# Weighted sums two steps at a time, the head gate in portions, and the input in one load

## What was changed

In the tokenizer the host lays each image out as the 128 partitions hold it, edge included, and one transfer loads it. In the expert attention there are four probability buffers instead of three; at every fourth tile TensorE makes the weighted sums of two steps. The table of small jobs is rewritten: all stand at even tiles, and the head gate's matmuls, all at tile 22 of the last head before, are cut into three portions at tiles 18, 20 and 22. The final norm begins ahead of another job of GpSimd, the last products are made in place, and the rows of maxima share a tile with the transposed features, which makes room for the fourth buffer.

```diff
-                        for hh in range(2):
-                            rows = slice(64 * hh, 64 * hh + 64)
-                            sp.dma_start(xs[u][rows, 0:NP, :, :].rearrange("c m s v -> c m (s v)"),
-                                         xr[bass.ds(b, 1), hh].rearrange("a c m f -> (a c) m f")
-                                         ).then_inc(x_in[u], 16)
-
-                            edge = x[bass.ds(b, 1), :, T - 1, :].rearrange("a c v -> (a c) v")
-                            sp.dma_start(xs[u][rows, NP, :, :],
-                                         edge.unsqueeze(1).to_broadcast([C, 4, V])).then_inc(x_in[u], 16)
+                        sp.dma_start(xs[u][:, :, :, :].rearrange("p m s v -> p (m s v)"),
+                                     x[bass.ds(b, 1)].rearrange("a p f -> (a p) f")).then_inc(x_in[u], 16)
...
-SLOT_ITEMS = {1: ("m", 1), 3: ("r", 1), 17: ("r", 0), 19: ("m", 0)}
-EXTRA_ITEMS = {(0, 0): ("v", 0), (0, 4): ("v", 1), (1, 5): ("x", 0), (1, 7): ("x", 1), (1, 9): ("q", 0),
-               (1, 11): ("q", 1), (1, 13): ("k", 0), (1, 15): ("k", 1), (1, 18): ("fxT", 0), (1, 21): ("s", 0),
-               (1, 23): ("s", 1), (2, 5): ("q", 2), (2, 7): ("q", 3), (2, 18): ("f1", 0), (2, 20): ("f1", 1),
-               (3, 2): ("f2", 0), (3, 18): ("foT", 0), (3, 22): ("fg", 0)}
+SLOT_ITEMS = {2: ("m", 1), 4: ("r", 1), 12: ("r", 0), 14: ("m", 0)}
+EXTRA_ITEMS = {(0, 0): ("v", 0), (0, 6): ("v", 1), (1, 6): ("x", 0), (1, 8): ("x", 1), (1, 10): ("q", 0),
+               (1, 16): ("q", 1), (1, 18): ("fxT", 0), (1, 20): ("k", 0), (1, 22): ("k", 1), (2, 0): ("s", 0),
+               (2, 6): ("s", 1), (2, 8): ("q", 2), (2, 10): ("q", 3), (2, 16): ("f1", 0), (2, 18): ("f1", 1),
+               (2, 22): ("f2", 0), (3, 16): ("foT", 0), (3, 18): ("fg", 0), (3, 20): ("fg", 1), (3, 22): ("fg", 2)}
 GATE_AT = (12, 13, 14, 15, 18, 19)
-MIXED_AT, OUT_AT = (0, 1, 4, 5), (6, 7, 9, 10)
+MIXED_AT, OUT_AT = (0, 1, 4, 5), (1, 2, 5, 6)
+FG_TILES = ((0, 1, 2), (3, 4, 5), (6, 7))
...
-    probs = st.sb("probs", [P, 3, NE, 512])
+    probs = st.sb("probs", [P, 4, NE, 512])
...
-                    wait(pe, "foT_sb", b + 1)
-                    for t in range(NT):
+                    if j == 0:
+                        wait(pe, "foT_sb", b + 1)
+                    for t in FG_TILES[j]:
                         last = nc.tensor.matmul(ps_m[:, NH * t:NH * t + NH], fT[:, P * t:P * t + P],
                                                 tw.fw("fgate"), start=True, stop=True)
-                    last.then_inc(s["fg_mm"], 1)
+                    if j == 2:
+                        last.then_inc(s["fg_mm"], 1)
...
-                        if p % 2 == 0:
+                        if p % 4 == 0:
                             if p > 0:
...
+                                values(g, n, p // 2 - 2)
                                 values(g, n, p // 2 - 1)
                             elif not (first and n == 0):
+                                values(g - 1, (n - 1) % NH, NSTEP - 2)
                                 values(g - 1, (n - 1) % NH, NSTEP - 1)
...
                 if j == 0:
-                    wait(act, "pv_mm", NSTEP * g + step - 2)
-                nc.scalar.activation(probs[:, step % 3, 2 * j:2 * j + 2, 0:w], ring[(2 * p) % 3][:, :, 0:w], ACT.Exp,
+                    wait(act, "pv_mm", NSTEP * g + step - 3)
+                nc.scalar.activation(probs[:, step % 4, 2 * j:2 * j + 2, 0:w], ring[(2 * p) % 3][:, :, 0:w], ACT.Exp,
                                      scale=float(DH) ** 0.5).then_inc(s["s2_exp"], 1)
...
                     if n == 3 and not first:
                         add_mixed(b - 1)
+                        norm_center(heads(y), 2 * (b - 1) + 1)
                     if head_before:
                         gate_products(g - 1, (n - 1) % NH)
                     if n == 0 and not last:
                         normalise(b + 1)
                     if n == 3 and not first:
-                        norm_out(b - 1)
+                        norm_scale(y, "fn_g", "fn_b", 2 * (b - 1) + 1)
...
+def by_quarter(x):
+
+    padded = np.concatenate([x, np.repeat(x[:, :, T - 1:, :], STRIDE, axis=2)], axis=2)
+    blocks = padded.reshape(B, C, NP + 1, 2, 4, V).transpose(0, 3, 1, 2, 4, 5)
+    return np.ascontiguousarray(blocks).reshape(B, P, (NP + 1) * 4 * V)
```

More of the change, by code:

```diff
@@ L202, in tokens @@
         emb_mm, emb_sb, tr_mm, h_out = st.steps("emb_mm emb_sb tr_mm h_out")
-        xr = x.rearrange("b c (m h s) v -> b h c m (s v)", h=2, s=4)
         with nc.Block() as block:
@@ L261, in _ @@
                     for u in range(U):
-                        pe.wait_ge(x_in[u], (i + 1) * 64)
+                        pe.wait_ge(x_in[u], (i + 1) * 16)
                         embed(i * U + u, u)
@@ L1311 @@
 NTILE = 2 * NSTEP
-assert len(QUERY_STEPS) == NSTEP and NTILE % 3 == 0 and NSTEP % 3 == 0
-SLOT_ITEMS = {1: ("m", 1), 3: ("r", 1), 17: ("r", 0), 19: ("m", 0)}
-EXTRA_ITEMS = {(0, 0): ("v", 0), (0, 4): ("v", 1), (1, 5): ("x", 0), (1, 7): ("x", 1), (1, 9): ("q", 0),
[3 rows of a table removed]
+assert len(QUERY_STEPS) == NSTEP and NTILE % 3 == 0 and NSTEP % 4 == 0
+SLOT_ITEMS = {2: ("m", 1), 4: ("r", 1), 12: ("r", 0), 14: ("m", 0)}
+EXTRA_ITEMS = {(0, 0): ("v", 0), (0, 6): ("v", 1), (1, 6): ("x", 0), (1, 8): ("x", 1), (1, 10): ("q", 0),
[3 rows of a table added]
 GATE_AT = (12, 13, 14, 15, 18, 19)
-MIXED_AT, OUT_AT = (0, 1, 4, 5), (6, 7, 9, 10)
+MIXED_AT, OUT_AT = (0, 1, 4, 5), (1, 2, 5, 6)
+FG_TILES = ((0, 1, 2), (3, 4, 5), (6, 7))
 TAIL_KINDS = ("fxT", "f1", "f2", "foT", "fg")
@@ L1463, in causal_heads @@
     sees = st.sb("sees", [64, S], BF16)
-    m_rows = st.sb("m_rows", [NE, 2, 512], F32R)
     live = [st.sb(f"live{n}", [P, S], BF16) for n in range(NH)]
@@ L1485, in causal_heads @@
     y = st.sb("y", [P, NT, D])
-    fT = st.sb("fT", [64, S])
+    fT_m = st.sb("fT_m", [64 + NE, S])
+    fT = fT_m[0:64, :]
+    m_rows = fT_m[64:64 + NE, :].bitcast(F32R).rearrange("p (a k) -> p a k", k=512)
     hx = st.sb("hx", [65, S])
@@ L1489, in causal_heads @@
     fz = st.sb("fz", [P, 2, NT])
-    o = st.sb("o", [P, NT, D])
     ring = [st.ps(f"ring{i}", [P, 2, 512]) for i in range(3)]
@@ L1544, in read @@
             wait(engine, "foT_sb", b)
-        elif kind == "fg":
+        elif kind == "fg" and j == 2:
             wait(engine, "fg_sub", b)
@@ L1588, in results @@
                 wait(sp, "z_add", b + 1)
-                sp.dma_start(out[bass.ds(b, 1)].rearrange("a (t p) f -> p (a t) f", p=P), o[:, :, :]
+                sp.dma_start(out[bass.ds(b, 1)].rearrange("a (t p) f -> p (a t) f", p=P), y[:, :, :]
                              ).then_inc(s["stored"], 16)
@@ L1666, in values @@
                     last = nc.tensor.matmul(ps_o[32 * e:32 * e + 32, q0 - 512 * c:512], v[:, kb, n, :],
-                                            probs[:, step % 3, e, 0:w], start=kb == 0, stop=step in (3, NSTEP - 1),
+                                            probs[:, step % 4, e, 0:w], start=kb == 0, stop=step in (3, NSTEP - 1),
                                             tile_position=(0, 32 * e))
@@ L1804, in body @@
                             query_tile(g + 1, (n + 1) % NH, p)
-                        if p % 2 == 0:
+                        if p % 4 == 0:
                             if p > 0:
-                                if n == 0 and p == 2:
+                                if n == 0 and p == 4:
                                     wait(pe, "v_sb", 2 * b + 1)
-                                if n == 0 and p == 18:
+                                if n == 0 and p == 12:
                                     wait(pe, "v_sb", 2 * b + 2)
+                                values(g, n, p // 2 - 2)
                                 values(g, n, p // 2 - 1)
                             elif not (first and n == 0):
+                                values(g - 1, (n - 1) % NH, NSTEP - 2)
                                 values(g - 1, (n - 1) % NH, NSTEP - 1)
@@ L1825, in _ @@
             g = NH * B - 1
+            values(g, NH - 1, NSTEP - 2)
             values(g, NH - 1, NSTEP - 1)
-            for item in [("r", 1), ("fxT", 0), ("f1", 0), ("f1", 1), ("f2", 0), ("foT", 0), ("fg", 0)]:
+            for item in [("r", 1), ("fxT", 0), ("f1", 0), ("f1", 1), ("f2", 0), ("foT", 0), ("fg", 0), ("fg", 1), ("fg", 2)]:
                 read(pe, *prev)
@@ L2065, in live_out @@
                 wait(dve, "f2_mm", b + 1)
-                wait(dve, "z_o", b)
+                wait(dve, "stored", 16 * b)
                 nc.vector.scalar_tensor_tensor(y[:, :, :].rearrange("p t f -> p (t f)"),
@@ L2149, in body @@
                                 norm_step(mixed, 2 * (b - 1), MIXED_AT.index(p))
-                            elif (n, p) == (2, 22):
+                            elif (n, p) == (2, 20):
                                 live_hidden(b - 1)
@@ L2213, in gate_residual, with norm_center @@
```

(19 more changed lines are left out.)

## The program it belongs to

```python
sx = jnp.einsum('bsh,ndh->bnsd', x, hl_w) + hl_b[None, :, None, :]
q = jnp.einsum('bnsd,neod->bneso', sx, wq)
k = jnp.einsum('bnsd,nod->bnso', sx, wk)
v = jnp.einsum('bnsd,nod->bnso', sx, wv)
scores = jnp.einsum('bnesd,bntd->bnest', q, k) * d ** 0.5 + causal
att = jax.nn.softmax(scores, axis=-1)
qkv = jnp.einsum('bnest,bntd->bnesd', att, v)
...
hn = layernorm(mixed + resid, ln_g, ln_b)
...
hx = jax.nn.relu(jnp.where(pm, 0.0, fx @ fc1_w.T + fc1_b))
hx = jnp.where(pm, 0.0, hx @ fc2_w.T + fc2_b)
hx = layernorm(hx + fx, fnorm_g, fnorm_b)
fout = hx.reshape(b, s, h)
fg = jax.nn.softmax(fout @ fgate_w.T, axis=-1)
return (fout.reshape(b, s, nh, d) * fg[..., None]).reshape(b, s, h)
```

## Where the time went without the edit

| what | before |
|---|---|
| median of three runs | 4388.75 us |
| profiled execution, its span | 4380.21 us, 4378.4 us |
| TensorE matmul busy | 3901.6 us (89%) |
| VectorE, ScalarE busy | 2588.3 us (59%), 2012.2 us (46%) |
| tokenizer, 41 to 212 us: TensorE busy, granted clock | 145.71 us, 0.95 |
| expert attention, 1680 to 4330 us: TensorE busy, granted clock | 2488.99 us, 0.89 |

### One profiled run, no edit

One profiled execution on the slowest core, in us unless ns is written; L12 is line 12 of the kernel. 1 busy time (PEld: TensorE's weight loads), 2 busy tenths in 40 slices (PEclk: granted clock), 3 DMA queues, 4 the chain that ended last, 5 costly groups with the idle time before them and its releaser, 6 DMA issues.

```text
span 4378.4 us, 79044 instructions
## 1 busy us (share of the span) xinstructions
PE 3901.6 (89%) x29564; PEld 2128.8 (49%) x29564; DVE 2588.3 (59%) x4042; ACT 2012.2 (46%) x2844; POOL 853.5 (19%) x792
## 2 busy tenths in 40 slices
PE   8767798859999967999999999999999999999994
PEld 4367444435555544445444544544544544544542
DVE  0155455544555436777676676676777676676661
ACT  0033344423333323665465555555566555564552
POOL 0023111110111110122222213213223213223214
PEclk9955799969999977998797898897999897997985
DMA  9900000000000002221121211212121211112110
GB/s 190 155 1 0 1 0 0 0 1 1 0 0 0 0 9 49 38 38 37 32 38 28 40 33 33 41 28 38 31 39 37 40 32 34 35 32 40 31 23 5
DMA packets 103990, 132.53 MB, mean 30 GB/s; under 512 B 47193, under 2 KB 80089, under 8 KB 103641
## 3 DMA queue, kind: packets, MB, share of 16 engines
q1 hardware_dynamic: 103659, 127.86, 16.2%
HBM read 38.61 MB, written 4.19 MB: 10 GB/s over the span
## 4 chain that ended last, share of the span: by engine, by line
PE 47%; DVE 6%; ACT 6%; issue 4%; POOL 1%; SPq 0%; DMA 0%; DVEq 0%; ACTq 0%; POOLq 0%
PE exp_ps_o L1666 14%; PE exp_ring L1651 10%; PE exp_ring L1627 8%; PE exp_ring L1639 5%; ACT exp_probs L1841 5%; PE exp_ps_m L1697 4%; DVE exp_neg_max L1957 3%; PE exp_ps_m L1681 1%; PE exp_ps_m L1751 1%; PE exp_ps_m L1689 1%; PE exp_ps_m L1719 1%; PE exp_ps_m L1714 1%; PE exp_ps_m L1728 1%; DVE exp_oT L1982 1%; ACT exp_fT L1876 1%
## 5 line engine op out<-in xcount | busy, mean ns | idle before, releaser
L1957 DVE TENSOR_REDUCE exp_neg_max<-exp_ring 128x2 f32<-128x1024 f32 (+3 forms) x1536 | 1449.0, 955 | 634.5 <-PE exp_ring L1639 457.3
L1841 ACT ACTIVATE exp_probs<-exp_ring 128x1024 f32<-128x1024 f32 (+3 forms) x1536 | 1223.5, 808 | 906.1 <-PE exp_ring L1639 760.5
L1651 PE MATMUL exp_ring<-exp_q,exp_k 49*128 49x512 f32 (+3 forms) x3072 | 754.6, 471 | 50.5 <-DVE exp_neg_max L1957 31.4
L1627 PE MATMUL exp_ring<-exp_k,exp_q 48*128 48x512 f32 (+3 forms) x3072 | 701.9, 444 | 86.9 <-ACT exp_probs L1841 65.6
L1666 PE MATMUL exp_ps_o<-exp_probs,exp_v 128*32 128x512 f32 (+3 forms) x6144 | 731.3, 551 | 5.8 <-ACT exp_probs L1841 5.8
L1639 PE MATMUL exp_ring<-exp_masks 64*128 64x128 bf16 x8192 | 652.1, 237 | 0.0
L1651 PEld LDWEIGHTS exp_ring<-exp_q,exp_k 49*128 49x128 f32 x3072 | 325.0, 201 | 639.5 <-DVE exp_neg_max L1957 312.8
L1627 PEld LDWEIGHTS exp_ring<-exp_k,exp_q 48*128 48x128 f32 x3072 | 331.7, 206 | 204.2 <-ACT exp_probs L1841 148.9
L1639 PEld LDWEIGHTS exp_ring<-exp_masks 64*128 64x128 bf16 x8192 | 267.2, 103 | 174.6 <-issue 82.7
L1206 DVE TENSOR_REDUCE att_neg_max<-att_ps_s 128x1 f32<-128x1024 f32 x128 | 156.3, 1221 | 139.6 <-PE att_ps_s L1044 138.7
L1068 PE MATMUL att_ps_o<-att_probs,att_v 128*65 128x512 f32 x512 | 238.5, 593 | 0.0
(11 more groups left out here) (297 smaller groups left out, 4882.8 us busy)
## 6 DMA issues: line engine op xcount, KB each, us to landing
tok_x<-x SPq DMA_DIRECT2D x32, 1024.0 KB, 13.3
exp_q<-exp_q_hi SPq DMA_DIRECT2D x512, 64.0 KB, 2.3
exp_k<-exp_k_hi SPq DMA_DIRECT2D x128, 128.0 KB, 2.4
exp_q<-exp_q_lo SPq DMA_DIRECT2D x256, 64.0 KB, 2.3
exp_k<-exp_k_lo SPq DMA_DIRECT2D x128, 64.0 KB, 2.4
exp_live<-exp_sees SPq DMA_DIRECT2D x256, 32.0 KB, 2.0
exp_q<-exp_m_rows SPq DMA_DIRECT2D x256, 4.0 KB
out<-exp_o SPq DMA_DIRECT2D x16, 256.0 KB, 2.4
```

What stands on the lines that cost most here:

```text
L1627: last = nc.tensor.matmul(slot[:, e, 0:w], q_in[n][j][64 * e:64 * e + 48, P * qb:P * qb + P], k_in[n][64 * e:64 * e + 48, 512 * c:512 * c ...
L1651: last = nc.tensor.matmul(slot[:, e, 0:w], k_in[n][64 * e:64 * e + 49, P * kb:P * kb + P], q_in[n][j][64 * e:64 * e + 49, q0:q0 + w], star ...
L1841: nc.scalar.activation(probs[:, step % 3, 2 * j:2 * j + 2, 0:w], ring[(2 * p) % 3][:, :, 0:w], ACT.Exp, scale=float(DH) ** 0.5).then_inc(s ...
L1957: nc.vector.tensor_reduce(neg_max[:, c, 2 * j:2 * j + 2, qb], ring[(2 * p + 1) % 3][:, :, 0:w], axis=AX_X, op=ALU.max, negate=True).then_i ...
```

## A guess before measuring

TensorE was taken to bound the expert attention, losing mainly to its clock. 4388.75 - 105 (clock) - 20 (input load) + 35 (bare tiles less shared start) is near 4300 us, range 4120 to 4430 us.

## On the chip

New time over old: 1.0162, so slower.

The changed kernel takes 4462.22 us, the median of four runs (4460.51 to 4472.97), against 4398.94 us for the kernel before, timed beside it: a ratio of 1.0162, 95% interval 1.0098 to 1.0226. The forecast was 4300 us.

The account below looks back on a forecast made before the run.

Parts of the forecast that it names:

- the price of a bare tile: Expert attention: each of perhaps 8 more tiles a head without filler waits about 0.1 us, 50 us over 64 heads.
- The input load saves 20 us.: Embedding: one contiguous load takes away most of the 23.0 us in which it waits for its data, 20 us.
- The head gate at the turn of images lets the clock fall, and portions give 105 us back.: Expert attention, 15 image turns: a third of each half-clock stretch could return, 210 us in all; half taken, 105 us.
- Some eight more bare tiles a head, at 0.1 us each, cost 50 us.: Expert attention: sums behind 6 of 24 tiles instead of 12, jobs on even tiles; 50 us lost over 64 heads.
- Pairing gives back 10 to 20 us by a shared start.: Expert attention: paired sums' shared start returns 10 us to 20 us of the bare tiles' 50 us, leaving 35 us.
- The strongest way to a slower time: Clock falls every turn, bare tiles wait 0.2 us, about 100 us, less 20 us input: 4465 us; slower by over 1%: 0.16.

## Afterwards

### Why the prediction was wrong

The main cause of the slower time is that TensorE waits longer for ScalarE. In each of the 24 tiles of a head TensorE makes a key tile and then a query tile, and the query tile has to wait until ScalarE has taken the exponentials of the key tile before. Weighted sums or a small job between two query tiles cover this wait; a query tile with neither before it is called bare here. The new arrangement of sums and jobs leaves 844 bare tiles where 355 were, and other ones, and the wait goes from 65.6 to 268.2 us, 203 us more. In the expert attention TensorE's idle time grew by 210 us (202.0 to 411.8 us) and its busy time fell by 97 us (2520.4 to 2423.4 us); with the start 33 us earlier that is the 80 us by which the profiled span grew. With the four jobs of every head put back behind tiles 1, 3, 17 and 19, and the head gate's portions at tiles 20, 21 and 22, the wait was 144.8 us and the kernel took 4364.71 us instead of 4462.22 us.

The step of the prediction that failed is the price of a bare tile. It put some eight more of them a head at about 0.1 us each, 50 us; the runs showed 7.8 more a head, as it said, but 203 us more wait. With 203 in place of 50 its own sum comes to about 4450 us, beside 4462.22 us measured.

One way through the parts, by runs in which one part at a time is added. The step is given by the medians and, in brackets, by the ratios to the kernel before, timed beside each; the last column is TensorE's busy and idle time from the first query tile to the end, in one profiled execution of each:

| kernel | median, us | step, us | ratio, 95% interval | busy, idle, us |
|---|---|---|---|---|
| before (beside the first of these) | 4389.44 | | | 2520.4, 202.0 |
| contiguous input load | 4367.05 | -22 (-21) | 0.9952 (0.9903 to 1.0002) | 2546.8, 202.6 |
| and the head gate in portions at tiles 20, 21, 22 | 4231.54 | -136 (-109) | 0.9704 (0.947 to 0.9938) | 2390.7, 211.7 |
| and paired sums, fourth buffer, earlier norm | 4344.59 | +113 (+112) | 0.9959 (0.9911 to 1.0008) | 2398.2, 313.3 |
| and the sixteen other jobs | 4364.71 | +20 (+21) | 1.0006 (0.9969 to 1.0042) | 2381.8, 362.0 |
| and the four jobs of every head, portions at 18, 20, 22: the change | 4462.22 | +98 (+68) | 1.0162 (1.0098 to 1.0226) | 2423.4, 411.8 |

Idle time grew by 102 us with the paired sums, by 49 us with the sixteen jobs and by 50 us with the four. In that last step the wait for exponentials grew by more, 123 us, in part in place of other waits, and busy time grew by 42 us, so about half of the step is work that ran slower.

The steps depend on their order: with the head gate whole, paired sums made no difference that can be told (4357.74 us beside 4367.05 us), and with paired sums the portions made none (4344.59 us beside 4357.74 us).

Point by point:

- *The input load saves 20 us.* Right: 22 us by the medians. The interval just reaches no change, but the expert attention starts 32.7 us earlier in the changed kernel's trace, the wait of 23.0 us for data is gone, and the embedding's matmuls take 115.4 us instead of 123.5 us. One transfer of 2176 KB lands in 8.5 us, where one of the 1024 KB transfers took 13.3 us. The Trainium skill, "DMA: Bandwidth & Descriptors", section "Why small descriptors are slow", puts a fixed cost on every packet; this agrees with the traces, in which the same 132.5 MB move in 64310 packets instead of 103990, though no run separates the packets from the number of transfers.
- *The head gate at the turn of images lets the clock fall, and portions give 105 us back.* The mechanism is borne out in the main, and alone it was worth 136 us by the medians and some 110 us by the ratios: with the load and the portions, slices of 10 us under a clock of 0.6 fell from 40 to 12 of 190, and the mean granted clock from 1680 to 4180 us rose from 0.88 to 0.95, where 0.50 is the 1.2 GHz level and 1.00 the 2.4 GHz level. But three of eleven turns still fell for some 40 us, so the head gate is not all of it. In the changed kernel this gain did not survive: its mean clock is 0.90 against 0.89 before, as long falls became short dips, now also inside the images. That busy time fell by 97 us, near the 105 us, is in part luck. An estimate from the mean clock of the expert attention, 0.88 and 0.89, gives the clock some 30 us of it, and the sums' own busy time fell by 36 us (731.3 to 695.3 us).

  The first portion of the head gate stands at tile 18, where query tiles wait longest for exponentials. TensorE waits there, does the portion, and then works at about half speed:

```profile
2484.05 0.39 PE L1620 MATMUL exp_ring<-exp_k,exp_q 48*128 48x256 f32 x2 [1.46 <-ACT exp_probs L1839]
...
2484.40 0.74 PE L1722 MATMUL exp_ps_m<-f,exp_fT_m 64*128 64x4 f32 x4
...
2487.24 0.79 PE L1620 MATMUL exp_ring<-exp_k,exp_q 48*128 48x512 f32 x2
2487.84 0.43 PE L1632 MATMUL exp_ring<-exp_masks 64*128 64x128 bf16 x4
2488.20 3.21 PE L1659 MATMUL exp_ps_o<-exp_probs,exp_v 128*32 128x512 f32 x16
```

  Elsewhere in the trace such a query tile takes 0.47 us, and the sums of two steps 1.92 us. In each of the 14 images inside the loop the mean clock of the 6 us behind this tile was between 0.52 and 0.61. With the four jobs back and the portions at tiles 20 to 22 the tile waited 0.00 us, and the clock there was 1.00 in all 14. The Trainium skill, "TensorE: Matmul & The Clock Gate", section "HAM oscillation — how this bites in real kernels", describes a loop in which a wait of TensorE for a transfer throttles it again in every round, so that the work behind each wait starts slow. The dip here agrees in part: the work behind the wait starts slow, but the wait is for ScalarE and of 1.46 us, shorter than the waits in the Trainium skill's example. And behind query tile 18 of the second head, which waits 0.84 us with no portion behind it, the clock stayed at 1.00 in all 14 images.
- *Some eight more bare tiles a head, at 0.1 us each, cost 50 us.* The count was right, the price was wrong: a bare tile waits 0.32 us on average in the changed kernel, 0.16 us before. Which tiles are bare decides: with the old table and paired sums 661 were bare, and the wait was 101.5 us. Before, jobs stood behind tiles 1, 17 and 19, and query tiles 2, 18 and 20 waited nothing; afterwards they wait 0.44, 0.94 and 0.31 us. ScalarE needs about 0.97 us for an exponential of 1024 elements (1.93 us for two), and TensorE has only one query and one key tile to do meanwhile, the key tile of 128 columns at tile 2. At tiles 18 and 20 a copy of ScalarE for a small job comes ahead of the exponential as well, which makes some 43 us. The three tiles come to 106 us over 63 heads. Tiles 6, 10 and 14 give 93 us more; about half of that is there with paired sums and the old table too (0.15, 0.39 and 0.43 us a head).
- *Pairing gives back 10 to 20 us by a shared start.* The sums' busy time did fall, from 691.4 to 676.3 us with paired sums on top of the portions, at a lower mean clock. But the three large waits of TensorE grew by 97 us, 46 us of it for VectorE's maxima, which the prediction did not count at all. What part of that is due to the earlier norm, which came with it, was not tried.
- *The strongest way to a slower time, 4465 us: the clock as bad as before, and 0.2 us for each bare tile.* (Its terms add up to 4469 us.) The time came within 3 us of it, by luck: idle time grew by 210 us instead of 100 us, and busy time fell by 97 us in exchange.

Left open: whether the dips at tile 18 come from the wait or from the portion behind it, since the run without them moved both. The gap of some 2.3 us at the loop's turn is not the head gate's doing, for it stays with the portions (2.29 us). It goes with the loop: in every trace the 13 turns inside the loop have a gap, 0.99 to 3.98 us, and the turns into it and out of it, which are written out, have none over 0.1 us. What makes it was not tried.

### What to carry to other kernels

In a pipeline like this one, where TensorE keeps two other engines supplied in turn, a small job is filler, and its worth is set by what stands next to it. It was worth most behind a tile whose exponential is long while TensorE's own next tiles are narrow, or where ScalarE has a copy to make first, and nothing could be seen of it behind a tile that has other filler already. Price a moved job from the wait at the very tile it leaves: the average of 0.16 us for a bare tile before hid the 0.31 to 0.94 us of the tiles that this change laid bare. And where several changes come together, time them one by one: the portions and the load alone made 4231.54 us, and the rest of the change brought 4462.22 us.

### What the runs showed of the hardware that was not expected

- The same gap at the turn of images (2.11 and 2.29 us) was followed by half clock for some 40 us in one order of jobs and for some 4.5 us in another. In the first, all the four-column matmuls stood right before the gap (1.72 us for fourteen of them), in the second only a quarter of them. That shifts the odds and does not settle a turn: in the second order three of eleven turns still fell for some 40 us. And at the turn out of the loop, where the longest wait is 0.54 us, the kernel before ran at 0.50 from 4148 to 4188 us, while with the load alone, the same work behind a wait of 0.55 us ran at 1.00.
- At half clock TensorE can be busy without a break (10.00 us of 10 in three slices of one fall, with the load alone) and still stay at 0.50. So a TensorE that the page shows at 89% busy still had 33 of 190 slices of 10 us under a clock of 0.6.
